# Layer-0 Q/K projected transposed and spread by 0/1 matrices, in one block with attention

**Profile.** One profiled execution on the slowest core, in us unless ns is written; L12 is line 12 of the kernel. 1 busy time (PEld: TensorE's weight loads), 2 busy tenths in 40 slices (PEclk: granted clock), 3 DMA queues, 4 the chain that ended last, 5 costly groups with the idle time before them and its releaser, 6 DMA issues. The chain is left out here.

```text
span 412.6 us, 7972 instructions; the slowest of 8 cores (408.3 to 412.6 us)
## 1 busy us (share of the span) xinstructions
PE 358.2 (87%) x2478; PEld 256.0 (62%) x2478; DVE 245.0 (59%) x474; ACT 187.7 (45%) x370; POOL 74.9 (18%) x111
## 2 busy tenths in 40 slices
PE   0387898899999999997869799999699999799996
PEld 0266697576466465462438588888588657356764
DVE  2779845994877878771015674467935432576540
ACT  0435664024766766668834333424233522454430
POOL 2267770000000000000000440202423112000000
PEclk9996998556999999999995989999989999999999
DMA  7800000000000000000008998000000000500000
GB/s 188 159 9 0 3 2 0 4 0 3 4 2 3 4 2 4 2 3 3 1 2 256 322 335 289 1 2 1 1 2 0 2 0 2 204 0 2 1 2 13
DMA packets 6296, 18.88 MB, mean 46 GB/s; under 512 B 1264, under 2 KB 3568, under 8 KB 5488
## 3 DMA queue, kind: packets, MB, share of 16 engines
q1 hardware_dynamic: 6256, 18.37, 14.7%
HBM read 18.11 MB, written 0.13 MB: 44 GB/s over the span
## 5 line engine op out<-in xcount | busy, mean ns | idle before, releaser
L654 DVE TENSOR_REDUCE a_part<-v_raw 128x4 f32<-128x512 f32 (+1 forms) x94 | 56.3, 633 | 10.8 <-PE v_raw L521 7.3
L609 ACT ACTIVATE a_prob<-v_raw 128x512 f32<-128x512 f32 (+1 forms) x89 | 46.1, 548 | 30.8 <-PE v_raw L543 22.5
L609 ACT ACTIVATE a_prob<-a_ring 128x512 f32<-128x512 f32 (+1 forms) x71 | 38.6, 569 | 21.8 <-PE a_ring L543 17.3
L654 DVE TENSOR_REDUCE a_part<-a_ring 128x4 f32<-128x512 f32 (+1 forms) x66 | 39.8, 627 | 13.6 <-PE a_ring L521 12.8
L513 PE MATMUL v_raw<-kz,qz 64*128 64x512 f32 (+3 forms) x113 | 44.8, 478 | 1.0 <-ACT vz L598 1.0
L563 PE MATMUL a_O<-a_prob,vz 128*32 128x512 f32 (+3 forms) x384 | 40.1, 505 | 3.8 <-ACT a_prob L609 3.7
L535 PE MATMUL v_raw<-qz,kz 64*128 64x512 f32 (+3 forms) x103 | 38.8, 431 | 1.4 <-DVE a_part L654 1.3
L513 PE MATMUL a_ring<-kz,qz 64*128 64x512 f32 (+3 forms) x79 | 32.3, 473 | 0.3 <-PEq L159 0.3
L535 PE MATMUL a_ring<-qz,kz 64*128 64x512 f32 (+3 forms) x89 | 32.3, 426 | 0.2 <-DVE a_part L654 0.2
L513 PEld LDWEIGHTS v_raw<-kz,qz 64*128 64x128 f32 x113 | 22.5, 222 | 16.0 <-issue 15.4
L1476 DVE TENSOR_REDUCE a_neg_max<-a_S 128x1 f32<-128x256 f32 (+3 forms) x16 | 13.2, 824 | 19.5 <-PE a_S L1378 19.5
(11 more groups left out here) (228 smaller groups left out, 948.8 us busy)
## 6 DMA issues: line engine op xcount, KB each, us to landing
wf<-in_wf SPq DMA_DIRECT2D x6, 384.0 KB, 6.4
wq<-in_wq SPq DMA_DIRECT2D x1, 2048.0 KB, 28.8
a_wo<-in_wo SPq DMA_DIRECT2D x1, 2048.0 KB, 8.7
wd<-in_wd SPq DMA_DIRECT2D x1, 1792.0 KB, 25.6
wg<-in_wg SPq DMA_DIRECT2D x1, 1760.0 KB, 16.2
wu<-in_wu SPq DMA_DIRECT2D x1, 1760.0 KB, 21.3
first<-in_x_tok SPq DMA_DIRECT2D x4, 256.0 KB, 5.9
x_tok<-in_wkv SPq DMA_DIRECT2D x1, 1024.0 KB, 12.1
```

Of the source, the lines that this page charges most:

```text
L609: act.activation(prob[:, n // HG % RING, hh, 0:w], bank_of(("E", n))[:, 0:w], ACT.Exp).then_inc(exp_done, 1)
L654: dve.tensor_reduce(part[:, c, g % 2, by_side(hh), slot:slot + w // P], bank_of(("S", step))[:, 0:w].rearrange("p (b x) -> p b x", x=P), AX.X,
```

**Old kernel.**

| what | value |
|---|---|
| time, median of 3 runs | 414.83 us (413.51 to 415.11) |
| time of the profiled execution | 414.18 us |
| span of its slowest core | 412.6 us |
| TensorE busy, whole span | 358.2 us (87%) |
| VectorE busy | 245.0 us (59%) |
| ScalarE busy | 187.7 us (45%) |
| GpSimd busy | 74.9 us (18%) |
| granted TensorE clock, 30 to 40 us | 0.72 of full speed |
| granted TensorE clock, 75 to 100 us | 0.52 of full speed |
| granted TensorE clock, 100 to 210 us | 1.00 of full speed |
| TensorE busy, 10 to 20 us | 2.65 us |
| TensorE busy, 20 to 60 us | 33.61 us |

**Reference program.**

```python
xn = _layernorm(x, axis=-1)                      # x: 1 x 1024 x 256
...
def _L0_attn_ref(x, Wq, bq, Wk, bk, Wv, bv, Wo, bo):
    def proj(W, bias):
        y = jnp.einsum('bsd,ed->bse', x, W) + bias
        return y.reshape(b, s, NUM_HEADS, D_K).transpose(0, 2, 1, 3)   # 16 heads of 16
    Q, K, V = (proj(Wq, bq), proj(Wk, bk), proj(Wv, bv))
    cos, sin = _rope_cache(s)
    Q = _apply_rope(Q, cos, sin)      # even: e*cos - o*sin, odd: e*sin + o*cos
    K = _apply_rope(K, cos, sin)
    scores = jnp.einsum('bhqd,bhkd->bhqk', Q, K) * (1.0 / math.sqrt(D_K))
    scores = jnp.where(causal[None, None], scores, -jnp.inf)
    probs = jax.nn.softmax(scores, axis=-1)
    att = jnp.einsum('bhqk,bhkd->bhqd', probs, V)
...
```

**Change tried.** Q and K are projected with the weights as the stationary operand, so that the result comes out as 128 feature rows by 512 tokens. A unit `u` is one of eight: K or Q, one half of the heads (`g`), one half of the tokens (`c`). Each is projected twice, once plain and once with the even and odd features swapped, so that rotation becomes two products with tables in the same layout and one sum. The result is split into hi and lo. Then TensorE multiplies it by 0/1 matrices (`pick`), 32 rows for each of four row groups, which puts the 16 rows of every head and part where the score operand wants them; the copies out of PSUM add the row of ones. The 128 transposes of `p_zq` and `p_zk` are gone. The rotary tables are transposed on the chip (16 transposes of 128 x 128).

Normalisation works on token halves. The first two units are made ahead of the attention steps. The other six (12 projections and 6 spreads) and the 8 tiles of values are put between the steps of the same block, at steps 1 to 38. The order of the phases becomes (0,0), (1,0), (0,1), (1,1), ..., so that the first 24 units need only those first two. The loads are cut finer and put in the order of their use. The factor on the scores moves into the exponential's scale, and the square root moves from ScalarE to GpSimd.

```diff
...
-def project_values(pe, out, t, xn_hi, xn_lo, wv):
...
-def norm_project0(nc, w, x0, xn_tok, xn_hi, xn_lo, ident, zero, qz, kz, vz, wv, v_raw):
...
+def attention0(nc, w, x0, xn_tok, xn_hi, xn_lo, ident, zero, qz, kz, vz, wv, diag_ident, diag_mask, diag_mask_t, att):
...
+    PROJ = tuple((kind, g, c) for g in range(2) for c in range(NC) for kind in (1, 0))
+    NU = len(PROJ)
+    TP = H0 // 4
+    PLACES = (((0, 0), (DH0, 0), (3 * DH0, 1)), ((0, 0), (DH0, 1), (3 * DH0, 0)))
+    DVE_COPIES = [(u, n) for u in range(2) for n in (1, 3)]
+    ACT_COPIES = [(u, n) for u in range(2) for n in (0, 2)] + [(u, n) for u in range(2, NU) for n in range(TP)]
+    PHASES = ((0, 0), (1, 0), (0, 1), (1, 1), (2, 0), (2, 1), (3, 1), (3, 0))
...
-    NB, NV, RING = 7, 4, 3
+    NB, RING = 7, 3
+    TABLES = {0: (0, 0), 1: (0, 1), 3: (1, 0), 4: (1, 1)}
+    Z = lambda u: [("Z", TP * u + n) for n in range(TP)]
+    BEFORE = [("B", 0), ("B", 1), ("X", 0), ("X", 1), ("B", 2)] + [("J", j) for j in range(4)] + Z(0) + \
+             [("B", 3), ("B", 4), ("X", 2), ("X", 3)] + Z(1)
+    J_STEP = {2 * u + n: 5 * u - 9 + n for u in range(2, NU) for n in range(2)}
+    Z_STEP = {u: J_STEP[2 * u + 1] + 8 for u in range(2, NU)}
+    V_STEP = {t: 5 * t + 3 for t in range(NT)}
...
+    ring_jobs = list(BEFORE)
     for step in range(STEPS):
         ring_jobs += [("S", step)] if step < ALL else []
-        ring_jobs += [("E", step - LAG)] if 0 <= step - LAG < ALL else []
+        ring_jobs += [("R", step - LAG)] if 0 <= step - LAG < ALL else []
         ring_jobs += [("m", p) for p in range(NP) if M_STEP[p] == step]
+        ring_jobs += [("J", j) for j in J_STEP if J_STEP[j] == step]
+        ring_jobs += [job for u in Z_STEP if Z_STEP[u] == step for job in Z(u)]
+        ring_jobs += [("V", t) for t in V_STEP if V_STEP[t] == step]
...
+                def project(j):
+                    kind, g, c = PROJ[j // 2]
+                    bank = bank_free(("J", j))
+                    if j % 8 == 0:
+                        pe.wait_ge(w_lo_done[g], 3 * NK)
+                    if j in (0, 4):
+                        pe.wait_ge(lo_done, TH // PAIR * (c + 1))
+                    three_pass(pe, bank[:, :], [(w["w0_hi"][:, k, j % 2, kind, g, :], w["w0_lo"][:, k, j % 2, kind, g, :],
+                                                 xn_hi[:, k, half(c)], xn_lo[:, k, half(c)]) for k in range(NK)])\
+                        .then_inc(proj_ready, 1)
+                def spread(u):
+                    kind, g, c = PROJ[u]
+                    if u == 0:
+                        pe.wait_ge(pick_set, 6)
+                    pe.wait_ge(r_lo_done, u + 1)
+                    banks = [bank_free(job) for job in Z(u)]
+                    for part in range(2):
+                        for n, bank in enumerate(banks):
+                            rows = slice(2 * DH0 * n, 2 * DH0 * n + 2 * DH0)
+                            last = pe.matmul(bank[:, :], pick[rows, kind, part, :], split[rows, u % 2, part, :],
+                                             start=part == 0, stop=part == 1)
+                            if part == 1:
+                                last.then_inc(z_ready, 1)
+                def values(t):
+                    bank = bank_free(("V", t))
+                    if t == 0:
+                        pe.wait_ge(wv_lo_done, 2)
+                        pe.wait_ge(v_hi_done, 3)
+                    out = bank[:, 0:D]
+                    three_pass(pe, out, [(xn_hi[:, k, tok(t)], xn_lo[:, k, tok(t)], wv["wv_hi"][:, k, :], wv["wv_lo"][:, k, :])
+                                         for k in range(NK)], stop=False)
+                    pe.matmul(out, wv["ident_r"][:, :], wv["bv_hi"][:, :], start=False, stop=False)
+                    pe.matmul(out, wv["ident_r"][:, :], wv["bv_lo"][:, :], start=False, stop=True).then_inc(v_ready, 1)
...
+                pe.wait_ge(*w["ident_loaded"])
+                for kind, n in BEFORE:
+                    if kind != "Z":
+                        {"B": table_transposed, "X": norm_transposed, "J": project}[kind](n)
+                    elif n % TP == 0:
+                        spread(n // TP)
...
+                    for j in J_STEP:
+                        if J_STEP[j] == step:
+                            project(j)
+                    for u in Z_STEP:
+                        if Z_STEP[u] == step:
+                            spread(u)
+                    for t in V_STEP:
+                        if V_STEP[t] == step:
+                            values(t)
...
+                def rotated_hi(u):
+                    act.wait_ge(rot_done, u + 1)
+                    if u >= 2:
+                        act.wait_ge(z_ready, TP * (u - 1))
+                    act.activation(split[:, u % 2, 0, :], rot[:, u % 2, :], ACT.Copy).then_inc(r_hi_done, 1)
+                def operands_out(u):
+                    kind = PROJ[u][0]
+                    for v, n in ACT_COPIES:
+                        if v == u:
+                            act.wait_ge(z_ready, TP * (u + 1))
+                            act.activation(operand(u, n), bank_of(("Z", TP * u + n))[:, :], ACT.Identity, bias=one[:, :] if kind else zero[:, :])\
+                               .then_inc(z_act_done, 1)
...
+                weights_hi(0)
+                act.wait_ge(*w["rope_loaded"])
+                for c in range(NC):
+                    tiles = slice(TH * c, TH * c + TH)
+                    for n, table in enumerate((w["rope_c"][:, tiles, 1, :], w["rope_s"][:, tiles, 1, :])):
+                        act.activation(tab_tok[:, n, tiles, :].rearrange("p t (h d) -> p t h d", d=DH0),
+                                       table.unsqueeze(2).broadcast_to([P, TH, P // DH0, DH0]), ACT.Copy).then_inc(tab_set, 1)
+                table_out(0)
+                table_out(1)
+                norm_hi(0)
+                norm_hi(1)
+                table_out(2)
+                act.wait_ge(*w["wv_loaded"])
+                act.activation(wv["wv_hi"][:, :, :], w["wv"], ACT.Copy).then_inc(v_hi_done, 1)
+                act.activation(wv["bv_hi"][:, :], w["bv"][:, :], ACT.Copy).then_inc(v_hi_done, 1)
+                act.activation(wv["ident_r"][:, :], ident[:, :], ACT.Copy).then_inc(v_hi_done, 1)
+                rotated_hi(0)
+                rotated_hi(1)
+                operands_out(0)
+                table_out(3)
+                table_out(4)
+                norm_hi(2)
+                norm_hi(3)
+                operands_out(1)
+                act.wait_ge(*w["w1_loaded"])
+                weights_hi(1)
...
+                def rotated(u):
+                    pool.wait_ge(terms_done, 2 * u + 2)
+                    pool.tensor_tensor(rot[:, u % 2, :], terms[:, u % 2, 0, :], terms[:, u % 2, 1, :], ALU.add)\
+                        .then_inc(rot_done, 1)
+                    pool.wait_ge(r_hi_done, u + 1)
+                    if u >= 2:
+                        pool.wait_ge(z_ready, TP * (u - 1))
+                    pool.tensor_tensor(split[:, u % 2, 1, :], rot[:, u % 2, :], f32(split[:, u % 2, 0, :]), ALU.subtract)\
+                        .then_inc(r_lo_done, 1)
...
+                def rope(j):
+                    u, swapped = j // 2, j % 2
+                    kind, g, c = PROJ[u]
+                    if j == 0:
+                        dve.wait_ge(tab_done, 3)
+                    if j == 4:
+                        dve.wait_ge(tab_done, 2 * NC + 1)
+                    dve.wait_ge(proj_ready, j + 1)
+                    if u >= 2 and not swapped:
+                        dve.wait_ge(r_lo_done, u - 1)
+                    q = 2 * kind + g
+                    dve.scalar_tensor_tensor(terms[:, u % 2, swapped, :], bank_of(("J", j))[:, :], bias[:, swapped, q:q + 1],
+                                             tab[:, swapped, half(c)], ALU.add, ALU.mult).then_inc(terms_done, 1)
+                    if u < 2 and swapped:
+                        dve.wait_ge(terms_done, j + 1)
+                        dve.tensor_tensor(rot[:, u % 2, :], terms[:, u % 2, 0, :], terms[:, u % 2, 1, :], ALU.add)\
+                            .then_inc(rot_done, 1)
+                def rotated_lo(u):
+                    dve.wait_ge(r_hi_done, u + 1)
+                    dve.tensor_tensor(split[:, u % 2, 1, :], rot[:, u % 2, :], f32(split[:, u % 2, 0, :]), ALU.subtract)\
+                       .then_inc(r_lo_done, 1)
+                def operand_out(u, n):
+                    dve.wait_ge(z_ready, TP * (u + 1))
+                    dve.tensor_scalar(operand(u, n), bank_of(("Z", TP * u + n))[:, :], one[:, :] if PROJ[u][0] else zero[:, :],
+                                      None, ALU.add).then_inc(z_dve_done, 1)
...
+                norm_stats(0)
+                small(0, 0)
+                weights_lo_first()
+                for n in range(2, 6):
+                    small(0, n)
+                for t in range(TH):
+                    normed(t)
```

(141 more changed lines are left out.)

472 lines of the change are left out of this document (164 added, 308 removed).

**Forecast.** Ahead of attention a chain through all engines was taken as the bound, not TensorE's work; 414.8 - 29 (earlier start) + 21.5 (first 39 steps) - 4 (clock) gave 403 us, with 8 chances in 10 for 392 to 412 us.

**Outcome.** New time over old: 1.0061, so slower.

The changed kernel takes 417.86 us in the median of 20 runs (414.73 to 448.49), the kernel before, in 20 runs, 414.55 us (412.21 to 418.75). The ratio is 1.0061, with a 95% interval of 1.0036 to 1.0086: slower by 0.6%, where 403 us were forecast. Executions in which the cores of one die ran at a lower clock than the others are left out of every ratio here, and more of them occur with the changed kernel, which is why its plain median lies higher than the ratio says.

The account below looks back on a forecast made before the run.

Parts of the forecast that it names:

- The earlier start: Ahead of attention: by VectorE's queue the first step comes at 37 us, a gain of 29 us.
- The first 39 steps become TensorE-bound: First 39 attention steps: they turn from VectorE-bound into TensorE-bound; VectorE would need about 30 us and is hidden.
- The size of those steps: First 39 attention steps: 39 to 47 us, say 43, instead of 21.5, a loss of 21.5 us.
- the sum: TensorE's work in the first 39 steps: projections 17 us, values 8, spreads 3 to 11, pieces 11; say 43.
- The clock: TensorE's clock in the slow stretch to 100 us: denser work should keep it up, returning some 4 us.
- The rest is the same work: Rest of attention and later stages: the same work, with no term in the sum.
- The way to the other side: First 39 steps: serial spreads, bank waits and half clock make them 55 us and more, about 419 us; slower 0.10.
- the ring: Seven banks taken in fixed order, ScalarE's four copies behind each spread: TensorE waits between units; part of the 419 us case.

**Why the prediction was wrong.**

The main cause of the measured outcome: the change moves projections, values and spreads from the front, where TensorE often waited, into the first 39 attention steps, where TensorE has to do all of it in line. Those steps took 20.4 to 21.0 us before and take 54.3 to 59.7 us after, of which TensorE waits only 2.7 to 3.0 us. This took back all of the 32.4 us by which attention starts earlier. With the moved work put at every fifth step instead of scattered, the kernel was 3% faster than the one before (ratio 0.9701).

**The earlier start.** The forecast was a first step at 37 us, a gain of 29 us. It came at 33.4 us in the median of the cores, a gain of 32.4 us. The step holds, a little undersized.

**The first 39 steps become TensorE-bound.** Right as a mechanism. TensorE waits 2.7 us in 54.3. With the projections and values of these steps cut down by 20.6 us of matmuls it still waited only 3.9 us in them, at half clock. And with the same work grouped the steps took 46.7 us at the least, so the chain of the other engines did not hold them at 54.

**The size of those steps: the step that failed.** The forecast was 43 us (39 to 47), a loss of 21.5 us. Measured were 54.3 us on a core with a short half-clock stretch, a loss of 34. By kind, forecast against measured: pieces 11 and 16.5 us, projections 17 and 20.3, values 8 and 10.0, spreads 7 (the middle of 3 to 11) and 4.6, waits none and 2.7. The price of a 512-column matmul, forecast at 0.24 us, is 0.23 us within one projection, and the four row groups of a spread do overlap. What the sum lacked was the price of mixing: 26 blocks of work scattered among the pieces make 52 changes between 128, 64 and 32 rows, at about 0.1 us each. With the same work put at every fifth step, 26 changes, the steps took 46.7 to 47.6 us and the kernel 403.38 us in the median of the executions that the ratio counts.

How the 43 us become 54.3 can be followed from run to run. With the work grouped and 22 matmuls added ahead of the steps, so that the clock is at full throughout, they took 44.7 us, 1.7 us more than the sum. That it is so close is partly luck: the pieces, forecast at 11 us by halving the length of the old steps, took 12.9, and the spreads, forecast at 7, took 4.0. The same with the work scattered took 51.6 us on the core with least half clock (1.7 us of it), so scattering costs 6 to 7 us. Of these 2.1 us are waits, and 2.6 us is the estimate for 26 changes more at 0.1 us. That most of the remaining 1 to 2 us comes from lone pieces, which have no neighbour in the other half of the rows to overlap with, is likely but not shown. Without the added matmuls the steps had 9.9 us of half clock and took 54.3 us, and with 22.2 us of it 59.7 us.

**The clock.** The forecast was that denser work keeps it up and returns 4 us. The later part did gain as much: from step 39 to the end of the weighted sums it takes 122 us instead of 125.3 to 127.6, 3.9 us less in the median; only the core with half clock from 85.5 to 102.5 us took 127.4 us. For the 39 steps themselves the forecast failed. The clock fell to half (1.2 GHz) already at 23 to 31 us, in a stretch in which TensorE stood idle four times for 0.8 to 2.1 us (core 4, 20 to 33 us), and on some cores it stayed there until 50 us. Before, half clock lay on steps that VectorE bound, and was free. Now it lies on steps that TensorE binds: on the core whose first stretch lasted 24 us the 39 steps take 59.7 us, against 54.3 us where it lasted 7 us. When 22 matmuls were added in those waits, this first fall came on no core, the steps took 51.6 to 52.4 us on all of them, and the ratio to the kernel before went from 1.0061 to 0.988. The Trainium skill, "TensorE: Matmul & The Clock Gate", section "What's actually happening", says that the throttled state is the default and that activity releases it. That run agrees: with the added matmuls the granted clock from 20 to 33 us was 1.00 on every core, against 0.62 to 0.94 without them. Yet the kernel before has TensorE busy for 10.00 of 10 us at 80 to 90 us at clock 0.50, and the run with fewer matmuls for 9.77 of 10 us, also at 0.50. Both issue mainly pieces of 64 rows there; no run separates what of this goes with the half clock.

**The rest is the same work.** Nothing speaks against it, but the time is that of the slowest of eight cores, and the terms of the forecast are those of a typical one. For a core with a short half-clock stretch they come to -32.4, +34 and -4 us: its last weighted sum ends at 208.7 to 211.7 us, against 211.5 to 214.8 before. A typical core came out about as before (median 410.5 us, against 410.6 and 410.8 in two sets of executions of the kernel before), and the time, which is that of the slowest, became 0.6% longer, 2.5 us. In the profiled execution the slowest core is the one with the longest stretch of half clock.

**The way to the other side** was named as spreads that do not overlap, with the ring and half clock. Its figures, 55 us and more for the steps and 419 us, came close to the measured ones, mostly by another path. Of its parts, the half clock happened. The spreads overlapped (eight matmuls in 0.67 us), and ring waits were not what cost: the one notable wait, 2.5 us ahead of the last spread, was for GpSimd. When ScalarE's part of that chain was moved forward, the steps shortened by only 1.2 us.

What stays open: why the clock falls a second time at 81 to 91 us. It does not need the wait of 2.5 us beside it, since it fell on six of eight cores with that wait removed. It did not fall there in either kernel with grouped steps.

**What to carry to other kernels.**

When work is moved into idle time, ask at which clock and by which engine the target stretch is bound. Half clock was free here under a stretch in which VectorE was busy for 10.00 of 10 us; once TensorE bound, 12.3 us more of it cost 5.4 us. Price interleaved matmuls by the changes of row shape, not by columns alone, and put the blocks of full-height work together; here grouping took 6 to 7 us out of 51.6. On many cores with one time, a schedule whose waits sit ahead of a TensorE-bound stretch also pays for the unluckiest core: the first half-clock stretch lasted 7 us on one core and 24 us on another.

**What was not expected of the hardware.**

- Taking 20.6 us of matmuls out of a TensorE-bound stretch shortened it by 3.6 us, as the clock then stayed at half for 61 to 72 us on every core.
- Adding 22 matmuls whose results nobody reads made the kernel faster, from a ratio of 1.0061 to 0.988.
- The same program on eight cores of one chip had its first half-clock stretch last from 6.8 to 24 us, and their 39 steps lay up to 5.4 us apart.
- A change between matmuls of 128, 64 and 32 rows costs about 0.1 us, and eight matmuls of 32 rows by 512 columns in four row groups take 0.67 us together.
